# Opening loads in another order, bias rows stored ready, and engine orders with single steps moved, in a one-core block of convolution attention and a gated feed-forward

**Profiler page.** One profiled execution on the slowest core, in us unless ns is written; L12 is line 12 of the kernel. 1 busy time (PEld: TensorE's weight loads), 2 busy tenths in 40 slices (PEclk: granted clock), 3 DMA queues, 4 the chain that ended last, 5 costly groups with the idle time before them and its releaser, 6 DMA issues.

```text
span 171.5 us, 2546 instructions
## 1 busy us (share of the span) xinstructions
PE 164.6 (96%) x792; PEld 131.9 (77%) x792; DVE 124.8 (73%) x259; ACT 101.2 (59%) x166; POOL 78.9 (46%) x88
## 2 busy tenths in 40 slices
...
DMA packets 8271, 9.51 MB, mean 55 GB/s; under 512 B 896, under 2 KB 6208, under 8 KB 8256
## 3 DMA queue, kind: packets, MB, share of 16 engines
...
HBM read 8.23 MB, written 1.07 MB: 54 GB/s over the span
## 4 chain that ended last, share of the span: by engine, by line
PE 73%; DVE 8%; POOL 6%; DMA 4%; issue 3%; ACT 3%; ACTq 1%; POOLq 0%; DVEq 0%
PE psum L879 42%; PE psum L839 13%; PE psum L838 6%; POOL xs_b L428 4%; DMA kd<-in_kd 4%; PE psum L824 3%; DVE prod_a L626 2%; PE psum L811 2%; PE psum L855 2%; DVE tok L734 1%; PE psum L804 1%; POOL rstd L408 1%; DVE stats L716 1%; DVE xs_a L626 1%; PE psum L924 1%
## 5 line engine op out<-in xcount | busy, mean ns | idle before, releaser
L879 PE MATMUL psum<-hidden,wr 128*128 128x512 f32 (+1 forms) x312 | 67.6, 372 | 0.0
L879 PEld LDWEIGHTS psum<-hidden,wr 128*128 128x128 f32 x312 | 54.2, 188 | 9.7 <-POOL hidden L446 0.2
L685 DVE TENSOR_TENSOR hidden<-ring,hidden 128x512 fp32r<-128x512 f32 x36 | 27.0, 763 | 23.3 <-ACT hidden L565 23.3
L545 ACT ACTIVATE ring<-psum,scales 128x512 f32<-128x512 f32 x44 | 29.8, 687 | 18.8 <-PE psum L879 18.4
L565 ACT ACTIVATE hidden<-ring 128x512 fp32r<-128x512 f32 x44 | 26.7, 629 | 2.7 <-DVE ring L679 2.2
L440 POOL TENSOR_TENSOR kv<-tok,k 128x512 f32<-128x512 f32 x16 | 16.7, 1069 | 19.1 <-PE psum L839 16.8
L645 DVE TENSOR_REDUCE y<-qy 128x64 f32<-128x512 f32 x32 | 20.7, 670 | 0.1
L636 DVE TENSOR_TENSOR qy<-psum,tok 128x512 f32<-128x512 f32 x32 | 20.7, 673 | 0.0
L446 POOL TENSOR_TENSOR hidden<-ring,hidden 128x512 fp32r<-128x512 f32 x8 | 11.8, 1483 | 18.7 <-ACT hidden L565 18.7
L839 PE MATMUL psum<-kv,toep 128*128 128x256 f32 x64 | 19.0, 379 | 0.0
L406 POOL TENSOR_SCALAR rstd<-mv 128x4 f32<-128x4 f32 (+1 forms) x8 | 2.2, 278 | 33.8 <-DVE mv L719 27.4
...
## 6 DMA issues: line engine op xcount, KB each, us to landing
...
```

The source lines that it names most:

```text
L545: nc.scalar.activation(ring_of(b), src, func, scale=scale).then_inc(act_ready, 1)
L685: v.tensor_tensor(t[:, 1, b[2], :], ring_of(b), t[:, 0, b[2], :].bitcast(F32), ALU.subtract)\
L879: ins = nc.tensor.matmul(out, wt, xt, start=(i == 0), stop=(i == len(todo) - 1))
```

**Starting point.**

- time, median of 3 runs: 172.96 us (172.77 to 173.4)
- time of the profiled run: 173.3 us
- its span: 171.5 us
- PE busy: 164.6 us (96%)
- PE weight load busy: 131.9 us (77%)
- DVE busy: 124.8 us (73%)
- ACT busy: 101.2 us (59%)
- POOL busy: 78.9 us (46%)
- granted TensorE clock: full speed in all 40 slices
- chain that ended last: PE, DVE, POOL, DMA: 73%, 8%, 6%, 4%
- loads: filter table `spec`, `first` tiles, `kd`: 385, 320, 16 KB; 5.9, 4.3, 6.0 us from issue to landing

**Task.**

```python
q, k, v = (einsum('bld,ed->bel', u, W) + b for W, b in ((Wq, bq), (Wk, bk), (Wv, bv)))
# causal convolution along l, by FFT of length 512
k = irfft(rfft(ssm_k_kernel, 512) * rfft(k, 512))[..., :256] + ssm_k_D[:, None] * k
kv = k_heads * v_heads                          # 16 groups of 8 x 8 products
y = irfft(rfft(kv, 512) * rfft(ssm_kernel, 512))[..., :256] + kv * D[:, None]
y = (q_heads * y).sum(axis=1)                   # back to 8 x 256 x 128
x = layernorm(x + y.T @ Wo.T + bo)
h = silu(x @ w1.T * s1) * (x @ w2.T * s2)       # 512 wide
h = gelu(h @ h1.T * t1)
h = gelu(h @ h2.T * t2)
x = layernorm(x + h @ w3.T * s3)
```

**Modification.**

- The filter's table is the first transfer of SyncE's queue. It loses a third of its columns: the table `dft_odd` (the other one with every second column negated) is made on the chip by VectorE (`odd`) from a pattern of 1 and -1 that memsets write, and so is the mask.
- `spec` is the first step of TensorE, ahead of all `qkv`, is spread over two PSUM banks, and starts with a product that doesn't need the corrected tap. `kk` and `odd` are the first steps of VectorE.
- `bqkv` comes as 128 ready rows on SyncE's queue, not as one row broadcast by the transfer on ScalarE's; `kd` is now ScalarE's first transfer. Five small tensors become one transfer, `small`, of ready rows.
- The store of the long filter's lags is issued by SyncE ahead of the weights, and the third and fourth weight segment are issued behind the four `toep` loads that read it back.
- Warm-up matmuls have 512 and 192 columns in place of 512, 512 and 128.
- Single steps of all four lists change place or bank. Among them: `qkv 6` stands ahead of the first `fwd`; VectorE's `mul 0 1` and `mul 0 0` come ahead of `mul 0 2-3`, and `xbo 1`, `xbo 0` no longer stand together ahead of `mul 2`; GpSimd's `rs 1` comes behind `addx 3 1 2`; `wround 0` comes behind `nrm 0`.

```diff
-    qkv 0 @0; qkv 1 @1; qkv 2 @2; qkv 3 @3; spec @4; fwd 0 0 @5; fwd 0 1 @6; qkv 4 @7; qkv 5 @0; qkv 6 @1; qkv 7
-    @2; qkv 8 @3; qkv 9 @4; qkv 10 @6; inv 0 0 @7; inv 0 1; fwd 1 1 @0; fwd 1 0 @1; qkv 11 @2; qkv 12 @3; qkv 13
-    @5; qkv 14 @7; head 0 0 @4; head 0 1 @6; fwd 2 0 @2; fwd 2 1 @3; wtest @5; head 0 2 @7; head 0 3 @4; head 0
...
+    spec @56; qkv 0 @1; qkv 2 @7; qkv 1 @3; qkv 3 @2; qkv 6 @0; fwd 0 1 @7; fwd 0 0 @6; qkv 9 @4; qkv 4 @2; qkv 5 @1;
+    qkv 7 @3; qkv 8 @5; inv 0 0 @2; inv 0 1; qkv 10 @3; qkv 12 @6; fwd 1 0 @2; fwd 1 1 @4; qkv 11 @1; head 0 0 @7; qkv
+    13 @5; fwd 2 1 @6; wtest @3; qkv 14 @1; head 0 1 @3; head 0 3 @7; fwd 2 0 @5; qkv 15 @0; head 0 2 @1; head 0 5 @3;
+    head 0 4 @5; inv 1 0 @1; inv 1 1; head 0 6 @7; fwd 3 0 @0; fwd 3 1 @6; head 1 0 @5; inv 2 0 @3; head 0 7 @0; inv 2
...
-    qkve 0-1; kk; qkve 2-3; mul 0 3; mul 0 1-2; mulx 0 2; mul 0 0; mulx 0 1; mulx 0 3; qkve 4-8; mulx 0 0; qkve
-    9-10; mulx 1 1; mul 1 0; mul 1 3; mul 1 1-2; qkve 11-14; qy 0 0; xbo 1; xbo 0; mul 2 0; mul 2 3; mul 2 2; ys
...
+    kk; odd; qkve 0; qkve 2; qkve 1; qkve 3; mul 0 1; mulx 0 1; mul 0 0; mul 0 2-3; qkve 4; mulx 0 2-3; qkve 7; mulx 0
+    0; qkve 6; qkve 5; qkve 9; xbo 0; qkve 8; qkve 10; mul 1 0; mulx 1 1; qkve 12; qy 0 0; qkve 11; mul 1 3; mul 1 2;
+    qkve 13; mul 1 1; xbo 1; mul 2 2; qy 0 1; ys 0 0; qkve 14; mul 2 3; mul 2 0; ys 0 1; qy 0 2-3; qkve 15; mul 2 1;
...
-    xrev 0-3; spe 0-3; xrev 4; k2 0; wsum 0; wround 0; wsum 1-3; wround 1-3; wflag; k2 1-2; yT 0; nrm 0; yT 1;
...
+    xrev 0-1; spe 1; xrev 2; spe 2-3; spe 0; xrev 4; xrev 3; wsum 1; k2 0; wsum 0; wsum 2-3; wflag; wround 2-3; wround
+    1; k2 1-2; yT 0; nrm 0; wround 0; x1h 0; yT 1; act 0 0 0; hi 0 0 0; nrm 1; act 0 0 1; k2 3; act 0 0 3; hi 0 0 1; x1h
...
-    add 0 1; add 0 0; addx 2 1 0; addx 2 0 0; kv 0 0-1; add 1 0; kv 0 2-6; add 1 1; addx 2 1 1; kv 0 7; addx 2 1
-    2; addx 2 0 1; kv 1 0; addx 2 0 2; kv 1 1-7; kv 2 0-3; rs 0; kv 2 4-7; addx 3 0 0-2; addx 3 1 0-1; rs 1;
-    addx 3 1 2; kv 3 0-2; lop 0 0 1; lop 0 0 3; kv 3 3-7; rs 2; lop 0 1 1; lop 0 1 3; zrs 0; rs 3; lop 0 2 1;
-    lop 0 2 3; zrs 1; lop 0 3 1; lop 0 3 3; zrs 2; zrs 4
...
+    add 0 0-1; addx 2 1 0; addx 2 0 0; kv 0 0; kv 0 4; kv 0 3; kv 0 2; kv 0 1; kv 0 6; add 1 1; add 1 0; kv 0 5; addx 2
+    1 1; kv 0 7; addx 2 1 2; addx 2 0 1; kv 1 0; addx 2 0 2; kv 1 1-4; kv 2 1; kv 1 6; kv 1 5; kv 2 0; addx 3 0 0; kv 1
+    7; kv 2 3; kv 2 2; rs 0; kv 2 5; addx 3 0 1; kv 2 4; kv 2 7; addx 3 0 2; addx 3 1 0-1; kv 2 6; addx 3 1 2; rs 1; kv
+    3 0-1; lop 0 0 1; kv 3 2; lop 0 0 3; kv 3 5; kv 3 4; kv 3 6; rs 2; kv 3 3; lop 0 1 1; kv 3 7; lop 0 1 3; zrs 0; rs
+    3; lop 0 2 1; lop 0 2 3; lop 0 3 1; lop 0 3 3; zrs 1-2; zrs 4
 """
...
         def _(sp):
+            sp.dma_start(spec[:, 0:2 * L], a["spec"]).then_inc(loaded["spec"], 16)
             for i, (lo, hi) in enumerate(XT_PIECES):
                 if i == 0:
 
@@ -348,16 +350,20 @@
                 else:
                     sp.dma_start(xT[:, lo:hi, :], a["xT"][:, lo:hi, :]).then_inc(loaded[f"xT{i}"], 16)
                 if i == 1:
-                    sp.dma_start(spec[:, 0:3 * L + 2], a["spec"]).then_inc(loaded["spec"], 16)
-                if i == 2:
+                    sp.dma_start(bqkv[:], a["bqkv"]).then_inc(loaded["bqkv"], 16)
+                if i == 3:
                     sp.dma_start(idft[:], a["idft"]).then_inc(loaded["idft"], 16)
-            for t, name in ((woT, "woT"), (scales, "scales"), (s3, "s3")):
-                sp.dma_start(t[:], a[name]).then_inc(loaded["small"], 16)
-            for t, name in ((bo, "bo"), (s3_row, "s3_row")):
-                sp.dma_start(t[:], a[name].partition_broadcast(P)).then_inc(loaded["small"], 16)
-            for i in range(SEGS):
+            sp.dma_start(small[:], a["small"]).then_inc(loaded["small"], 16)
+            sp.wait_ge(lags_ready, 1)
+            sp.dma_start(lags_out.ap(), lags[:]).then_inc(lags_stored, 16)
+
+            def weights(i):
                 sp.dma_start(w[:, i * SEG:(i + 1) * SEG], a["w"][:, i * SEG:(i + 1) * SEG])\
                     .then_inc(loaded[f"w{i}"], 16)
+
+            for i in range(AHEAD):
+                weights(i)
+
             def toeplitz(i, far):
...
                 toeplitz(i, 0)
+            for i in range(AHEAD, SEGS):
+                weights(i)
...
-            act.dma_start(bqkv[:], a["bqkv"].partition_broadcast(P)).then_inc(loaded["bqkv"], 16)
+            act.dma_start(kd[P - 32:, :], a["kd"]).then_inc(loaded["kd"], 16)
             act.dma_start(lags[:, P - 1:], a["lags"]).then_inc(loaded["lags"], 16)
             act.dma_start(dcol[:], a["dd"]).then_inc(loaded["lags"], 16)
-            act.dma_start(kd[P - 32:, :], a["kd"]).then_inc(loaded["kd"], 16)
...
-                    if s[1] == 2:
-                        act.wait_ge(lags_ready, 1)
-                        act.dma_start(lags_out.ap(), lags[:]).then_inc(lags_stored, 16)
...
+            halves_of = sign.rearrange("p (n two) -> p n two", two=2)
+            v.memset(halves_of[:, :, 0], 1.0).then_inc(sign_ready, 1)
+            v.memset(halves_of[:, :, 1], -1.0).then_inc(sign_ready, 1)
+            v.memset(mask[:], 1.0).then_inc(mask_ready, 1)
+            dve.wait_ge(mask_ready, 1)
...
+                elif s[0] == "odd":
+                    dve.wait_ge(loaded["spec"], 16)
+                    dve.wait_ge(sign_ready, 2)
+                    v.tensor_tensor(dft_odd, dft, sign, ALU.mult).then_inc(odd_ready, 1)
...
                 if s[0] == "spec":
+                    pe.wait_ge(loaded["spec"], 16)
+                    near, far = into(s, 0), into(s, 1)
+
+                    def part(t, n):
+                        return t[:, n * P:(n + 1) * P]
+
+                    def add(out, table, n, lags, start, stop):
+                        return nc.tensor.matmul(part(out, n), part(table, n), lags, start=start, stop=stop)
+
+                    add(far, dft, 0, kkT[:, P:], True, False)
                     pe.wait_ge(kk_ready, 1)
-                    out = into(s)
-
-                    for part in (0, 1):
-                        f = slice(part * P, (part + 1) * P)
-                        near, far = (out[:, (2 * part + n) * P:(2 * part + n + 1) * P] for n in (0, 1))
-                        nc.tensor.matmul(near, dft[:, f], kkT[:, 0:P], start=True, stop=True)
-                        nc.tensor.matmul(far, dft_odd[:, f], kkT[:, 0:P], start=True, stop=False)
-                        ins = nc.tensor.matmul(far, dft[:, f], kkT[:, P:], start=False, stop=True)
-                    ins.then_inc(made["spec"], 1)
+                    for n in (0, 1):
+                        add(near, dft, n, kkT[:, 0:P], True, True)
+                    pe.wait_ge(odd_ready, 1)
+                    add(far, dft_odd, 0, kkT[:, 0:P], False, True)
+                    add(far, dft, 1, kkT[:, P:], True, False)
+                    add(far, dft_odd, 1, kkT[:, 0:P], False, True).then_inc(made["spec"], 1)
...
-SMALL = 5
-WARM = (512, 512, 128)
+WARM = (512, 192)
+AHEAD = 2
...
-        "bqkv": np.concatenate([i["bk"], i["bv"], i["bq"]]),
-        "spec": np.concatenate([fwd, odd, kkT, mask], axis=1),
+        "bqkv": rows(np.concatenate([i["bk"], i["bv"], i["bq"]])),
+        "spec": np.concatenate([fwd, kkT], axis=1),
         "idft": back,
...
+        "small": np.concatenate([woT, rows(i["bo"]), rows(i["ffn_w3_s"]), scales.reshape(P, 4 * KB),
+                                 i["ffn_w3_s"][:, None], np.zeros((P, 3), np.float32)], axis=1),
```

More of the change, by code:

```diff
@@ L54 @@
 PE_ORDER = """
-    qkv 0 @0; qkv 1 @1; qkv 2 @2; qkv 3 @3; spec @4; fwd 0 0 @5; fwd 0 1 @6; qkv 4 @7; qkv 5 @0; qkv 6 @1; qkv 7
-    @2; qkv 8 @3; qkv 9 @4; qkv 10 @6; inv 0 0 @7; inv 0 1; fwd 1 1 @0; fwd 1 0 @1; qkv 11 @2; qkv 12 @3; qkv 13
-    @5; qkv 14 @7; head 0 0 @4; head 0 1 @6; fwd 2 0 @2; fwd 2 1 @3; wtest @5; head 0 2 @7; head 0 3 @4; head 0
-    4 @2; head 0 5 @5; head 0 6 @3; qkv 15 @6; inv 1 0 @7; inv 1 1; head 0 7 @4; fwd 3 0 @6; fwd 3 1 @7; head 1
-    0 @2; inv 2 0 @5; inv 2 1; head 1 1 @6; head 1 2 @7; head 1 3 @5; head 1 4 @3; ytr 0 @4; head 1 5 @2; head 1
@@ L60 @@
[L60 to L69, removed]
@@ new lines @@
+    1; head 1 1 @1; head 1 2 @7; head 1 4 @6; head 1 3 @0; ytr 0 @5; head 1 6 @3; head 1 5 @1; wo 0 @5; head 2 1 @7;
+    head 2 0 @0; head 1 7 @5; head 2 3 @1; head 2 2 @3; x1tr 0 @6; ytr 1 @5; head 2 4 @0; wo 1 @2; up 0 0 @46; head 2 5
+    @7; inv 3 0 @1; head 2 7 @4; up 0 1 @53; head 2 6 @6; inv 3 1; x1tr 1 @2; up 0 3 @50; up 0 2 @17; head 3 0 @3; head
+    3 1 @6; ytr 2 @3; hid 1 0 1 @1; hid 1 0 0 @7; hid 1 0 2 @4; hid 1 0 3 @3; up 1 1 @61; wo 2 @4; head 3 2 @0; hid 2 0
+    1 @5; hid 2 0 0 @2; hid 2 0 2 @3; hid 2 0 3 @5; head 3 3 @7; up 1 0 @50; head 3 5 @2; up 1 2 @70; head 3 4 @3; down
@@ new lines @@
+    0 @6; up 1 3 @71; head 3 6 @0; ztr 0 @3; head 3 7 @5; hid 1 1 1 @0; hid 1 1 0 @1; hid 1 1 2 @2; ytr 3 @3; hid 1 1 3
```

(77 more changed lines are left out.)

18 lines of the change are left out of this document (5 added, 13 removed).

**Forecast.** TensorE's work was taken as unchanged, so its start and holes set the time. Gain of 2.0 less 1.29 leaves 0.7 us, plus 0.5 from shorter waits: 172.96 less 1.2, about 171.8 us, range 170.4 to 173.3.

**Outcome.** The kernel now needs 2.7% more time.

The kernel is slower. It took 177.64 us (median of 4 runs, 176.8 to 178.53) against 172.87 us for the kernel before on the same chip. The ratio is 1.0267, with a 95% interval of 1.0225 to 1.0308. The profiled run took 177.2 us, with a span of 175.4 us against 171.5.

What follows compares the result with a forecast made beforehand.

Steps and rivals of the forecast that it cites:

- holes before 70 us: TensorE's idle gaps before 70 us: any gain must be won there, since TensorE has hardly any from 70 us to the tail.
- the opening: Kernel start: with kd and the table first, spectrum copied by about 9 us, and VectorE's products start some 0.9 us earlier.
- GpSimd's chain of additions: GpSimd's adds ahead of its outer products: chained sooner, they let those start at about 18.4 us, 2.0 us earlier.
- the one addition of 1.29 us ahead of the inverse root: GpSimd's one more addition before the inverse root, ahead of chunk 1's transpose: takes 1.29 us off the 2.0 us gain.
- VectorE's first product: In the opening, held by the first forward transform: starts at about 10.9 us instead of 11.81, some 0.9 us earlier.
- GpSimd's outer products: GpSimd's step after its chained adds: starts at about 18.4 us instead of 20.37, 2.0 us earlier.
- The transpose for chunk 1: TensorE step that already waited 0.29 us for normalised rows: 2.0 less 1.29 leaves 0.7 us of gain there.
- The 0.5 us of shorter waits around it: Waits around the transpose for chunk 1: shorter, giving about 0.5 us more gain.
- The way to the other side: Extra step before first transform and 1.29 us before inverse root outweigh the opening, TensorE stalls: about 173.9 us; slower, chance 0.12.

**Why the prediction was wrong.**

The kernel was forecast to take 171.8 us, 1.2 us less than before. It took 177.64.

**The main cause.** VectorE's step `xbo 0`, which adds a bias to the first chunk of `x`, was moved forward in its list, to where VectorE is at 18.6 us; but the chunk, issued at 14.43 us right behind two weight segments of 704 KB, landed only at 21.38 us. VectorE stood for 2.78 us, TensorE behind it for 1.22 and 2.25 us, and then TensorE's clock was granted at only 0.56 to 0.75 of full speed between 27.5 and 32.5 us. Two runs show it from both sides. In the kernel before, with that one step moved forward and nothing else, the time was 177.88 us, and the ratio to the kernel before 1.0267 (1.0225 to 1.0310), of the size of the whole change, with a wait of 5.27 us. In the changed kernel, with the chunk issued ahead of the two segments and every engine list as it was, the wait was 0.24 us and the time 174.36 us as median of ten runs (171.49 to 177.11); with the warm-up of before as well it was 172.69 us, ratio 0.9995 (0.9976 to 1.0014).

**The step that failed.** The prediction said that TensorE's work is the same and that the time moves with its holes before 70 us, and that was right in the main (two new holes of together 0.65 us came behind 130 us). It then took the holes to get shorter: it followed the opening and GpSimd's chain of additions through the new order, and charged only the one addition of 1.29 us ahead of the inverse root. It never set a step of VectorE's list against the landing of its data. The numbers were there: the kernel before issues the chunk at 17.70 us, needs 5.8 us to land it, and does `xbo 0` at 26.2 us. The change brought the landing 2.1 us forward, to 21.4 us, and the step 7.6 us, to 18.6. A term was missing, not a size: 2.78 us of waiting, and the lower clock behind it.

**The opening.** VectorE's first product was forecast at 10.9 us and 0.9 us sooner; it came at 11.43 in the profiled run, 0.38 us sooner. Over the eight traces with the new loads it came at 10.54 to 11.79 us, with a mean of 11.05; the two traces with the old loads have 11.81 and 11.43. So it does come sooner, by some 0.6 us in the mean, and a single trace can't give the size. GpSimd's outer products were forecast at 18.4 and came at 18.71, and at 17.82 to 19.08 in the other traces with the new lists, against 20.33 and 19.95 with the old ones. The transpose for chunk 1 was to come 0.7 us sooner; with the chunk of `x` issued early it came at 66.05, which is 0.63 us sooner. The 0.5 us of shorter waits around it were partly there: between 35 and 70 us TensorE was idle for 0.36 us before, and not at all in that trace. So for the opening the mechanism and nearly its sizes were right.

The time did not follow. With the wait gone and the long warm-up, the new lists gave 172.69 us, ratio 0.9995 (0.9976 to 1.0014), and the old lists on the new loads 172.60, ratio 0.9970 (0.9939 to 1.0002): none to 0.3% of the 0.7% forecast. With the short warm-up the trace shows where a part goes: TensorE is idle 1.1 us more than before between 20 and 30 us, behind VectorE's evictions, and 0.63 us in two holes near 132 and 140 us. With the long one it shows neither, and its span is 0.8 us shorter than that of the kernel before, a difference that the medians (172.69 against 172.80 us) don't confirm.

**The way to the other side.** The time named for a slower outcome was 173.9 us, for GpSimd's extra addition ahead of the inverse root of chunk 1. That addition did not matter. With the chunk issued early, that inverse root started at 61.57 us, sooner than the 62.80 of the kernel before, after a wait of 0.19 us for VectorE and none for the addition, and the transpose behind it at 66.05 against 66.68. So "slower" came true by another way than the one that was named. The chance of 0.12 for "slower" and the upper bound of 173.3 were too low, in hindsight, for a change that moves dozens of steps in four in-order lists.

**The clock.** It was no part of the sum. The spans of the two profiled runs differ by 3.9 us (the medians by 4.8), and the windows split this as follows. TensorE is idle for 2.8 us more between 20 and 30 us and for 0.65 us in the two new holes near 136 and 144 us, and 1.35 us less in the opening, between 35 and 70 us and in the tail together: 2.1 us more in all. It is busy for 1.8 us more, and of this 1.7 us is the speed lost between 27.5 and 32.5 us. The first two are read off, and the 1.7 us is worked out from the granted clock; none was measured by a run of its own. The shorter warm-up was not the cause of the loss: with the old one the changed kernel took 179.22 us, and its clock fell to 0.50. Whether it costs once the wait is gone is less clear. In the old lists on the new loads the ten-run median was 173.52 us with the short and 172.60 with the long one. In the new lists with the chunk issued early it was 174.36 against 172.69, but there only the share of long runs differs, five of ten against one of ten, and the ratios of the others agree (0.9996 and 0.9995).

**Open.** Why `xbo 0` moved back next to `xbo 1` left the changed kernel at 176.5 us is known in part: a hole of 2.41 us, because the eviction `qkve 14` stands behind both additions there, accounts for the profiled run of 174.47 us, and not for the three of 176.3 to 178.0. How often and where the clock falls in the longer runs of the kernels with the short warm-up is not.
